# Loading the first unit's queries and keys from DRAM part by part, each part after its own store

## The chip, the cores and the metric

The kernel runs on the 8 cores of one Trainium2 chip. Each core has five engines with queues of their own: TensorE (PE), VectorE (DVE), ScalarE (ACT), GpSimd (POOL) and SyncE (SP), which here issues every DMA. A core's DMAs are carried out by 16 DMA engines. The cores don't exchange data: each works for itself and writes its own columns of the output. The metric is the device time in microseconds (us) of the slowest core.

## The reference, cut to what matters

A block of three layers on x of shape (2, 1024, 128): half a feed-forward layer on chosen tokens, causal attention with 16 heads of 8 dimensions, and the feed-forward layer again.

```python
x = x + 0.5 * _L0_ffn_ref(_layernorm(x), ...)
x = x + _L0_attn_ref(_layernorm(x), Wq, bq, Wk, bk, Wv, bv, Wo, bo)
x = x + 0.5 * _L0_ffn_ref(_layernorm(x), ...)

# _L0_attn_ref, with B, T, D = 2, 1024, 128 and H, hd = 16, 8
q, k, v = proj(Wq, bq), proj(Wk, bk), proj(Wv, bv)          # (B, H, T, hd)
q = q * cos + rotate_half(q) * sin
k = k * cos + rotate_half(k) * sin
scores = einsum('bhqd,bhkd->bhqk', q, k) / sqrt(hd)
attn = softmax(where(causal, scores, -inf))
out = einsum('bhqk,bhkd->bhqd', attn, v)
return einsum('btd,ed->bte', out.reshape(B, T, D), Wo) + bo
```

## The kernel before

Four cores share a batch element. Each computes attention for all 16 heads of its element and keeps 32 of the 128 output columns. Everything happens in one launch: the first feed-forward layer, attention, the last feed-forward layer.

**Parts.** Queries and keys are float32, and the scores are made with bf16 matmuls. So each is cut into `PARTS = 3` bf16 parts, high, middle and low, whose sum is the float32 value (p = 0, 1, 2). ACT makes parts 0 and 1 (`high`, `middle`, L995 and L1001); part 2 of the queries is made by POOL (`low`, L570) and that of the keys by DVE (`low`, L834). This is done for the first half of the tokens (h = 0, 512 tokens), then for the second (h = 1).

**The way through DRAM.** The parts stand in SBUF as `parts`, with one partition for each group of heads, dimension and head (128 in all). The score matmul needs another layout: 72 partitions, 3 x 8 x 3, over which it sums all nine products of a query part and a key part. The kernel goes through a scratch tensor in DRAM, `qk_scr` (`qk_parts` in the trace), of shape (queries or keys, half, 4 groups, 8 dimensions, 3 parts, 4 heads, 512 tokens). `store_part(h, which, p)` (L417) writes one part of one half for all groups. Then one group is read back:

- `load_queries(u, a)` (L396) fills partitions 24a to 24a + 23 of `q_set` (`q` in the trace) with part a: 8 rows of DRAM, each copied to three partitions.
- `load_keys(n, g)` (L389) fills the same three blocks of 24 partitions of `k_set` (`k`), each block with all 24 rows (8 dimensions x 3 parts) of the group, one DMA for a block.

A row is 4 heads x 512 tokens in bf16, 4 KB, so that each of these DMAs moves 24 rows, 96 KB.

**Units.** Attention is worked off in 8 units, (half of the queries, group of four heads), in the order (0,0), (0,1), (1,0), (1,1), ... Unit 0 needs the queries and the keys of half 0 and group 0 alone. A unit begins with 16 score tiles on PE (`score_tile`, L1068, psum<-k,q), whose row maxima DVE takes (`tile_max`, L861). Later come the transposed scores, the exponentials on ACT, and the products with the values (L1384). The order on all engines is written out by hand (`STEPS`, `BANKS`). The first tile of a unit waits for both of its semaphores, `keys_loaded` and `queries_loaded`, each at 16 times the number of DMAs.

**SP's queue around the change.** SP works in order, and a wait holds back all that is queued behind it. It runs twice through this, for h = 0 and h = 1:

```python
for p in range(PARTS):
    for which in range(2):
        store_part(h, which, p)
for which in range(2):
    sp.wait_ge(stored_parts[which][h], 16 * PARTS)
for u in (range(FIRST_LONG), range(FIRST_LONG, AHEAD))[h]:
    load_unit(u)
```

`load_unit` issues the unit's key loads, then its three query loads. For h = 0 these are units 0 and 1, for h = 1 unit 2.

Of the kernel before, what the change touches and what calls it, by code (L numbers as in the profile page):

```python
# [13 lines left out]
HD = D // H  # L14
# [9 lines left out]
TH = T // 2  # L24
# [9 lines left out]
HG = 4  # L34
G = H // HG
PARTS = 3
STACK = PARTS * PARTS * HD
# [10 lines left out]
FIRST_LONG = UNITS.index((1, 0))  # L48

AHEAD = 3  # L50
# [122 lines left out]
def build(nc, x_d, masks_d, pos_d, rw_d, rb_d, fqkv_d, fwo_d, fw1_d, fw2_d, ln1_d, ln2_d,  # L173
# [5 lines left out]
    with ctx:  # L179
        def sb(name, shape, dt=f32):  # L180
            return ctx.enter_context(nc.sbuf_tensor(name, shape, dt))

        def sem(name):
            return ctx.enter_context(nc.semaphore(name))
# [62 lines left out]
        parts = parts_cmp[:].rearrange("p (w n t) -> p w n t", w=2, n=PARTS)  # L247
# [33 lines left out]
        k_set = sb("k_set", [128, G, 2, HG, TH], bf16)  # L281
# [17 lines left out]
        qk_scr = nc.dram_tensor("qk_parts", (2, 2, G, HD, PARTS, HG, TH), bf16, kind="Internal").ap()  # L299
# [32 lines left out]
        hi_ready, rem_q_ready, rem_k_ready, mid_ready, low_q_ready, low_k_ready = (  # L332
            sem("hi_ready"), sem("rem_q_ready"), sem("rem_k_ready"), sem("mid_ready"), sem("low_q_ready"), sem("low_k_ready"))
        v_ps, v_ready = sem("v_ps"), sem("v_ready")
        stored_parts = [[sem(f"stored_parts{w}{h}") for h in range(2)] for w in range(2)]
        keys_loaded = [[sem(f"keys_loaded{h}{g}") for g in range(G)] for h in range(2)]
        queries_loaded = [sem(f"queries_loaded{u}") for u in range(len(UNITS))]
        shift_loaded = [sem(f"shift_loaded{u}") for u in range(len(UNITS))]
# [18 lines left out]
        def half(t, h):  # L357
            return t[:, HB * h:HB * h + HB]
# [7 lines left out]
        @block.sync  # L366
        def _(sp):
            def load(done, *pairs):
                for dst, src in pairs:
                    sp.dma_start(dst, src).then_inc(done, 16)  # L370

            for h in (1, 0):
                load(loaded_x[h], (half(xa, h), half(x_d, h)))
            load(loaded_r, (rw[:], rw_d.partition_broadcast(128)), (rb[:], rb_d.partition_broadcast(128)))
            load(loaded_p, (invf[:], invf_d.partition_broadcast(128)), (pos_i[:], pos_d))
            load(loaded_m, (masks[:], masks_d))
            load(loaded_f, (ln1[:], ln1_d), (ln2[:], ln2_d), (fqkv[:], fqkv_d), (fwo[:], fwo_d), (fw1[:], fw1_d), (fw2[:], fw2_d))
            load(loaded_a, (bv[:], bv_d.unsqueeze(0)), (bo[:], bo_d.partition_broadcast(128)),
                 (wqk[:], wqk_d), (bqk[:], bqk_d), (wv[:], wv_d), (wo[:], wo_d), (rope_c[:], rope_d))


            sp.wait_ge(minus_ready, 1)
            sp.dma_start(k_set[STACK:ROWS].rearrange("p g h j t -> p (g h j) t"),
                         minus_ones[STACK:ROWS].unsqueeze(1).to_broadcast([PARTS, G * 2 * HG, TH])).then_inc(minus_loaded, 16)

            def load_keys(n, g):

                for a in range(PARTS):
                    sp.dma_start(k_set[HD * PARTS * a:HD * PARTS * (a + 1), g, n].rearrange("p j t -> p (j t)"),  # L389
                                 qk_scr[1, n, g].rearrange("d p j t -> (d p) (j t)")).then_inc(keys_loaded[n][g], 16)  # L390

            def load_queries(u, a):

                h, g = UNITS[u]
                src = qk_scr[0, h, g, :, a].rearrange("d j t -> d (j t)")
                sp.dma_start(q_set[HD * PARTS * a:HD * PARTS * (a + 1), g, h].rearrange("p j t -> p (j t)"),  # L396
                             src.unsqueeze(1).to_broadcast([HD, PARTS, HG * TH])).then_inc(queries_loaded[u], 16)

            def load_unit(u):

                h, g = UNITS[u]
                for n in range(h + 1):
                    if (n, g) not in keys_sent:
                        keys_sent.append((n, g))
                        load_keys(n, g)
                for a in range(PARTS):
                    load_queries(u, a)

            keys_sent = []

            def store_part(h, which, p):
                cols = slice(TH * h, TH * h + TH)
                if p == 2:
                    sp.wait_ge((low_q_ready, low_k_ready)[which], h + 1)
                else:
                    sp.wait_ge((hi_ready, mid_ready)[p], 2 * h + which + 1)
                sp.dma_start(qk_scr[which, h, :, :, p].rearrange("g d j t -> (g d) j t"),  # L417
                             parts[:, which, p, cols]).then_inc(stored_parts[which][h], 16)


            for h in range(2):
                for p in range(PARTS):
                    for which in range(2):
                        store_part(h, which, p)
                for which in range(2):
                    sp.wait_ge(stored_parts[which][h], 16 * PARTS)
                for u in (range(FIRST_LONG), range(FIRST_LONG, AHEAD))[h]:
                    load_unit(u)


            for u, (h, g) in enumerate(UNITS):
                sp.wait_ge(st_taken, TAKEN_BEFORE["max", u, 0] + 1)
                sp.dma_start(q_set[STACK:ROWS, g, h].rearrange("p j (i c) -> p (j i) c", c=128),
                             shift[:, u % 2, :]).then_inc(shift_loaded[u], 16)
                if u + AHEAD < len(UNITS):
                    load_unit(u + AHEAD)

            sp.wait_ge(y_ready, 5)
            sp.dma_start(out_d, result[:]).then_inc(stored, 16)
            sp.wait_ge(stored, 16)  # L440
# [1065 lines left out]
```

## Time and profile before

| | us |
|---|---|
| median of 3 runs | 242.39 (241.95 to 242.86) |
| the profiled execution's own time | 242.1 |
| span in it, slowest core (core 6) | 240.4 |
| spans of the other cores | 238.2 to 239.8 |
| PE busy on core 6 | 215.7 (90%) |
| DVE busy | 177.6 (74%) |
| ACT busy | 128.3 (53%) |
| PE's only long wait for a load from `qk_parts` | 3.9 |

The span runs from a core's first instruction to its last; 1.7 us of the profiled execution lie outside it. Busy shares are means over stages of different kinds. The change touches one place, between the projections and the first score tiles, so that the stretch from about 61 to 83 us of the span is the one to look at. PE also fills gaps with matmuls whose results nobody reads (psum<-ones), and these count as busy.

### The profile page before, as it was taken

To read this page: it belongs to the slowest core of one execution; us is meant where nothing else is said; L and a number is where in the kernel's file an instruction comes from. 1 tells how busy PE (TensorE), PEld (TensorE's weight loads), DVE (VectorE), ACT (ScalarE), POOL (GpSimd) and SP (SyncE) were. 2 spreads that over 40 slices of the span, in tenths; PEclk is the share of its full clock that TensorE was granted. 3 is DMA by queue.
4 is the path that set the end of the run, shared out by engine and by line. 5 is a ranking of instruction groups with operands and counts; after the bars stand their busy time and mean duration, and the time that the engine had idled before them with its cause. 6 is when DMAs were issued, how large, how long until landed. Compare 5 with 4: busy or idle time off the path is not lost.

```text
span 240.4 us, 4993 instructions; the slowest of 8 cores (238.2 to 240.4 us)
## 1 busy us (share of the span) xinstructions
PE 215.7 (90%) x1775; PEld 117.7 (49%) x1784; DVE 177.6 (74%) x599; ACT 128.3 (53%) x303; POOL 68.5 (28%) x135
## 2 busy tenths in 40 slices
PE   6666999798876999999999999999999999789985
PEld 2326967563342433433344445445545565377672
DVE  6997687474865999999897787897840078886943
ACT  3630377313450044728867776875879953205931
POOL 4883280023572114140041023023115351005000
PEclk9995899999996799999999999999999999999999
DMA  3984000000236431305001001000000000000000
GB/s 98 267 189 156 0 3 3 0 0 0 87 128 188 135 123 55 98 1 151 1 3 51 3 1 52 3 0 5 0 5 3 3 1 3 0 0 3 1 3 22
DMA packets 6774, 11.08 MB, mean 46 GB/s; under 512 B 2172, under 2 KB 4572, under 8 KB 6493
## 3 DMA queue, kind: packets, MB, share of 16 engines
q1 hardware_dynamic: 6749, 10.76, 15.5%
q8 instruction: 14, 0.23, 0.4%
q14 instruction: 11, 0.09, 0.1%
HBM read 8.86 MB, written 1.70 MB: 44 GB/s over the span
## 4 chain that ended last, share of the span: by engine, by line
PE 41%; issue 7%; DVE 5%; POOL 2%; POOLq 0%; ACT 0%; DVEq 0%
PE psum L1068 26%; PE psum L1384 12%; PE psum L1398 1%; POOL rstd L514 1%; DVE stats L626 1%; DVE slots_t L675 1%; POOL shared L530 1%; DVE xa L882 1%; DVE parts_cmp L655 1%; PE psum L1404 0%; POOL base L536 0%; DVE slots_t L679 0%; DVE mv L630 0%; POOL base L537 0%; PE psum L1082 0%
## 5 line engine op out<-in xcount | busy, mean ns | idle before, releaser
L861 DVE CUSTOM_DVE_ANT_0 hidden<-psum,diagmask 128x128 bf16<-128x128 f32 (+7 forms) x128 | 89.0, 754 | 16.0 <-PE psum L1068 13.9
L1028 ACT ACTIVATE shared<-psum 128x512 f32<-128x512 f32 x144 | 74.9, 607 | 26.6 <-PE psum L1068 26.1
L1068 PE MATMUL psum<-k,q 72*128 72x512 bf16 (+1 forms) x192 | 50.4, 340 | 5.2 <-DMA q<-qk_parts 3.9
L1068 PE MATMUL psum<-q,k 75*128 75x512 bf16 (+2 forms) x192 | 45.5, 327 | 0.1
L1384 PE MATMUL psum<-shared,v 128*32 128x256 f32 (+1 forms) x640 | 37.8, 363 | 0.2 <-ACT rope_c L1045 0.2
L1068 PE MATMUL psum<-ones 128*128 128x512 bf16 x114 | 33.9, 410 | 2.4 <-DVE ones L789 2.1
L1068 PEld LDWEIGHTS psum<-k,q 72*128 72x128 bf16 x192 | 15.6, 100 | 29.8 <-DVE mx L861 15.2
L586 POOL TENSOR_SCALAR_AFFINE_SELECT shared<-shared 128x512 f32<-128x512 f32 x32 | 19.8, 635 | 31.0 <-ACT shared L1028 30.8
L1068 PEld LDWEIGHTS psum<-q,k 75*128 75x128 bf16 x192 | 16.4, 97 | 18.5 <-ACT shared L1028 6.3
L1384 PEld LDWEIGHTS psum<-shared,v 128*32 128x32 f32 x640 | 16.9, 109 | 16.1 <-issue 6.7
L597 POOL CAST max_of<-mx 128x16 bf16<-128x16 f32 x8 | 1.6, 196 | 63.1 <-DVE mx L861 54.9
L1068 PEld LDWEIGHTS psum<-ones 128*128 128x128 bf16 x122 | 11.9, 105 | 12.5 <-issue 3.8
L655 DVE SCALAR_TENSOR_TENSOR parts_cmp<-psum,xn,later 128x512 bf16<-128x512 f32 (+7 forms) x16 | 12.0, 811 | 0.7 <-PE psum L1082 0.7
L949 ACT ACTIVATE shared<-shared,nmx 128x127 f32<-128x127 f32 x32 | 12.3, 386 | 0.1
L521 POOL TENSOR_TENSOR rs<-ms,neghalf 128x1 f32<-128x1 f32 x4 | 2.3, 564 | 32.0 <-DVE ms L661 32.0
L908 ACT ACTIVATE xn<-xa,nmr,rstd 128x128 f32<-128x128 f32 x16 | 6.5, 482 | 8.4 <-POOL nmr L516 8.4
L514 POOL TENSOR_TENSOR rstd<-veps,neghalf 128x4 f32<-128x4 f32 x6 | 6.3, 1048 | 16.2 <-DVE veps L634 16.2
L861 DVE DVE_READ_ACCUMULATOR2_ANT mx<- 128x1 f32 x128 | 10.6, 83 | 0.0
L1068 PE MATMUL psum<-xn,slots_t 128*128 128x141 f32 x32 | 6.3, 371 | 4.2 <-DVE slots_t L675 4.2
L928 ACT ACTIVATE ht<-psum,ln 128x128 f32<-128x128 f32 x2 | 0.7, 367 | 17.0 <-PE psum L1180 17.0
L1039 ACT ACTIVATE shift<-psum 48x128 bf16<-48x128 f32 x8 | 2.1, 268 | 13.5 <-PE psum L1068 13.4
L1068 PE MATMUL psum<-shared,wqk 128*128 128x512 f32 x16 | 7.4, 603 | 2.0 <-ACT shared L985 2.0
(200 smaller groups left out, 306.9 us busy)
## 6 DMA issues: line engine op xcount, KB each, us to landing
k<-qk_parts SPq DMA_DIRECT2D x24, 96.0 KB
q<-qk_parts SPq DMA_DIRECT2D x24, 96.0 KB
qk_parts<-parts_cmp SPq DMA_DIRECT2D x12, 128.0 KB, 2.1
masks<-in_masks SPq DMA_DIRECT2D x1, 1024.0 KB, 8.0
rope_c<-in_rope SPq DMA_DIRECT2D x1, 1024.0 KB
xa<-in_x SPq DMA_DIRECT2D x2, 256.0 KB, 3.3
fw<-in_fw SPq DMA_DIRECT2D x2, 256.0 KB, 7.8
fwo<-in_fwo SPq DMA_DIRECT2D x1, 256.0 KB, 6.8
```

What stands on the lines that cost most here:

```text
L514: P.tensor_tensor(half(rstd, h), half(veps, h), neghalf[:, 0:HB], ALU.pow).then_inc(rstd_ready, 1)
L530: P.tensor_tensor(ktm[:, hs], kt[:].unsqueeze(1).to_broadcast([128, HG, 128]), headmask[:, hs].unsqueeze(2).to_broadcast([128, HG, 128]), ...
L586: last = P.affine_select(out=v, in_=v, compare_op=ALU.is_ge, fill=0.0, base=0, pattern=[[0, HG], [1, 128]], channel_multiplier=-1)
L626: V.bn_stats(stats[:, k], x[:, k]).then_inc(vec_step, 1)
L655: V.scalar_tensor_tensor(cmp[:, CMP_AT[k]:CMP_AT[k + 1]], wrow[:, 128 * k:T], xn[:, k, AUX_W:AUX_W + 1], later[:, 0:T - 128 * k], ALU.is_l ...
L675: V.tensor_scalar(slots_t[:, k], iota_row[:], rcol[:, k:k + 1], None, ALU.is_equal).then_inc(slots_t_ready, 1)
L861: V.tensor_tensor_reduce(out=junk_v[:, x % 3, 0:n], in0=psum[:, first_bank:first_bank + (n + 511) // 512].rearrange("p a c -> p (a c)")[:, ...
L908: last = A.activation(xn[:, k, 0:D], x[:, k], ACT.Identity, bias=nmr[:, k:k + 1], scale=rstd[:, k:k + 1])
L949: last = A.activation(prob[:, h, 0:KEEP], sc[:, h, 0:KEEP], ACT.Exp, bias=nmx[:, h:h + 1], scale=-1.0, accum_out=prob_sum[:, h:h + 1])
L1028: A.activation(p_buf[:, e % CHUNKS_KEPT, n * m:n * m + n, 0:512 // n], bank(BANK_OF["st", e, m][0]).rearrange("p (j q) -> p j q", j=n), AC ...
L1068: return M.matmul(out, w, m, start=start, stop=stop)
L1384: last = M.matmul(psum[VW * j:VW * j + VW, OUTPUT_BANK, q:q + hi - lo], v_set[:, kb, HG * g + j], p_buf[:, e % CHUNKS_KEPT, j, lo:hi], sta ...
```

## The change

The stores stay as they are, all six of a half issued one behind the other. For h = 0 the six loads of unit 0 are then issued in another order and shape. Each store has a semaphore of its own. The queries' part p is loaded after the queries' store of part p, then the keys' part p after the keys' store of part p. The query loads are the same DMAs as before. The key loads are cut differently: instead of one block of 24 partitions with all parts, a load now takes one part, 8 rows, and writes each of them to three partitions, p, p + 3, p + 6, ... up to 72. Unit 1's loads follow in the old shape. For h = 1 only the waits are written differently, and all six still stand ahead of unit 2's loads.

```diff
-        stored_parts = [[sem(f"stored_parts{w}{h}") for h in range(2)] for w in range(2)]
+        stored_parts = [[[sem(f"stored_parts{w}{h}{p}") for p in range(PARTS)] for h in range(2)] for w in range(2)]
...
+            def load_keys_part(n, g, p):
+
+                src = qk_scr[1, n, g, :, p].rearrange("d j t -> d (j t)")
+                sp.dma_start(k_set[p:STACK:PARTS, g, n].rearrange("p j t -> p (j t)"),
+                             src.unsqueeze(0).to_broadcast([PARTS, HD, HG * TH])).then_inc(keys_loaded[n][g], 16)
...
-            keys_sent = []
+            keys_sent = [(0, 0)]
...
                 sp.dma_start(qk_scr[which, h, :, :, p].rearrange("g d j t -> (g d) j t"),
-                             parts[:, which, p, cols]).then_inc(stored_parts[which][h], 16)
+                             parts[:, which, p, cols]).then_inc(stored_parts[which][h][p], 16)
...
-                for which in range(2):
-                    sp.wait_ge(stored_parts[which][h], 16 * PARTS)
-                for u in (range(FIRST_LONG), range(FIRST_LONG, AHEAD))[h]:
+                for p in range(PARTS):
+                    sp.wait_ge(stored_parts[0][h][p], 16)
+                    if h == 0:
+                        load_queries(0, p)
+                    sp.wait_ge(stored_parts[1][h][p], 16)
+                    if h == 0:
+                        load_keys_part(0, 0, p)
+                for u in (range(1, FIRST_LONG), range(FIRST_LONG, AHEAD))[h]:
                     load_unit(u)
```

The source of a key load is now a pattern of 3 copies x 8 rows with the copies outermost, and that of a query load is 8 rows x 3 copies with the rows outermost. The old key load walked 24 rows, one after another.

The order of SP's instructions before, from the last store of part 0 on (the numbers in a semaphore's name are queries or keys, 0 or 1, and the half):

```order
L417 DMA qk_parts<-parts_cmp 32x4x512 [waits mid_ready] x2
L417 DMA qk_parts<-parts_cmp 32x4x512 [waits low_q_ready]
L417 DMA qk_parts<-parts_cmp 32x4x512 [waits low_k_ready]
L389 DMA k<-qk_parts 24x2048 [waits stored_parts10,stored_parts00]
L389 DMA k<-qk_parts 24x2048 x2
L396 DMA q<-qk_parts 24x1x2048 x3
```

The same place on SP after the change (a third number is the part):

```order
L423 DMA qk_parts<-parts_cmp 32x4x512 [waits low_k_ready]
L402 DMA q<-qk_parts 24x1x2048 [waits stored_parts000]
L395 DMA k<-qk_parts 24x1x2048 [waits stored_parts100]
L402 DMA q<-qk_parts 24x1x2048 [waits stored_parts001]
L395 DMA k<-qk_parts 24x1x2048 [waits stored_parts101]
L402 DMA q<-qk_parts 24x1x2048 [waits stored_parts002]
L395 DMA k<-qk_parts 24x1x2048 [waits stored_parts102]
L389 DMA k<-qk_parts 24x2048 x3
```

The one wait for both last stores, ahead of all loads, has become six waits, each ahead of one load. The number of loads of unit 0 is six before and after. The last load is now one of keys. On PE, DVE, ACT and POOL the instructions and their order are the same.

## Rows read from the trace of the kernel before

**Rows 1.** The first line of the page: span of the slowest core.

```profile
span 240.4 us, 4993 instructions; the slowest of 8 cores (238.2 to 240.4 us)
```

**Rows 2.** PE in time order, core 6: start, length, work, idle before and releaser.

```profile
69.73 0.81 PE L1068 MATMUL psum<-ones 128*128 128x512 bf16 x3
74.48 1.55 PE L1068 MATMUL psum<-k,q 72*128 72x128 bf16 x6 [3.94 <-DMA q<-qk_parts]
```

**Rows 3.** SP's DMA issues in time order, core 6.

```profile
61.18 5.23 SPq L417 DMA_DIRECT2D qk_parts<-parts_cmp  x6
68.02 1.15 SPq L389 DMA_DIRECT2D k<-qk_parts  x3
69.21 2.19 SPq L396 DMA_DIRECT2D q<-qk_parts  x3
71.44 1.27 SPq L389 DMA_DIRECT2D k<-qk_parts  x3
72.75 2.04 SPq L396 DMA_DIRECT2D q<-qk_parts  x3
74.84 3.78 SPq L417 DMA_DIRECT2D qk_parts<-parts_cmp  x6
80.23 1.11 SPq L389 DMA_DIRECT2D k<-qk_parts  x3
81.39 2.12 SPq L396 DMA_DIRECT2D q<-qk_parts  x3
...
146.05 2.01 SPq L396 DMA_DIRECT2D q<-qk_parts  x3
```

**Rows 4.** First and last score tile by core (start us), cores 0, 2, 6, 7.

```profile
core 0 of [0, 1, 2, 3, 4, 5, 6, 7], span 238.4 us
L1068 PE MATMUL psum<-k,q x192: 217/377/631, 72.6 to 174.9; 72*128 72x512 bf16 x96, 72*128 72x128 bf16 x32, 72*128 72x256 bf16 x32, 72*128 72x384 bf16 x32
...
core 2 of [0, 1, 2, 3, 4, 5, 6, 7], span 239.0 us
L1068 PE MATMUL psum<-k,q x192: 216/377/634, 72.3 to 175.5; 72*128 72x512 bf16 x96, 72*128 72x128 bf16 x32, 72*128 72x256 bf16 x32, 72*128 72x384 bf16 x32
...
core 6 of [0, 1, 2, 3, 4, 5, 6, 7], span 240.4 us
L1068 PE MATMUL psum<-k,q x192: 217/378/634, 74.5 to 176.7; 72*128 72x512 bf16 x96, 72*128 72x128 bf16 x32, 72*128 72x256 bf16 x32, 72*128 72x384 bf16 x32
...
core 7 of [0, 1, 2, 3, 4, 5, 6, 7], span 238.2 us
L1068 PE MATMUL psum<-k,q x192: 216/377/634, 73.0 to 174.6; 72*128 72x512 bf16 x96, 72*128 72x128 bf16 x32, 72*128 72x256 bf16 x32, 72*128 72x384 bf16 x32
```

**Rows 5.** Stretches: length, engines' busy time, clock, share of 16 DMA engines, GB/s.

```profile
67.15:67.55 0.40, 0.40 (x5) 0.28 (x3) 0.40 (x1) 0.40 (x1) 0.00 (x0) 1.00 0.79 279
67.55:68.02 0.47, 0.47 (x2) 0.20 (x2) 0.20 (x1) 0.41 (x2) 0.23 (x1) 1.00 0.00 0
68.02:68.95 0.93, 0.93 (x5) 0.44 (x4) 0.44 (x1) 0.39 (x1) 0.92 (x1) 1.00 0.00 0
69.70:69.86 0.16, 0.13 (x1) 0.10 (x1) 0.00 (x0) 0.16 (x1) 0.16 (x1) 1.00 0.80 307
71.46:71.62 0.16, 0.00 (x0) 0.00 (x0) 0.00 (x0) 0.00 (x0) 0.16 (x1) 1.00 0.50 205
```

**Rows 6.** The same view, stretches around the three query loads of unit 7.

```profile
146.05:147.40 1.35, 1.35 (x40) 0.89 (x32) 0.98 (x3) 0.57 (x2) 0.64 (x1) 1.00 0.04 9
147.45:149.60 2.15, 2.12 (x24) 0.78 (x17) 1.11 (x3) 1.49 (x3) 0.00 (x0) 1.00 0.45 137
149.60:150.20 0.60, 0.60 (x4) 0.22 (x4) 0.60 (x1) 0.60 (x2) 0.00 (x0) 1.00 0.01 0
```

**Rows 7.** The same view, while unit 1's three query loads are all queued.

```profile
74.00:75.60 1.60, 1.12 (x5) 0.60 (x6) 0.82 (x5) 0.00 (x0) 0.00 (x0) 0.50 0.52 138
```

**Rows 8.** The same view, from unit 0's first tile to those of units 1 and 2.

```profile
74.48:82.27 7.79, 7.79 (x30) 3.58 (x30) 6.85 (x31) 0.00 (x0) 0.00 (x0) 0.61 0.53 173
82.27:88.87 6.60, 6.39 (x32) 2.32 (x32) 6.60 (x33) 1.57 (x4) 0.83 (x4) 1.00 0.39 120
```

## Prediction, made before the changed kernel ran

> **What bounds the kernel now.** I read the page first: the span of the slowest core, core 6, is 240.4 us [rows 1], PE is the busiest engine, and its list of waits has one entry for a DMA, 3.9 us, for a load of q. The view in time order shows where: PE finishes its filler matmuls at 70.54 and starts unit 0's first score tile at 74.48, released by a load from the scratch tensor [rows 2]. DVE, which takes the maxima, starts with that tile too. So in this place the path runs through SP's queue and the DMA engines, and nothing else is late.
>
> Next, SP's issues [rows 3]. The six stores of half 0 are issued by 61.18 + 5.23 = 66.41. SP then stands for 1.61 us until the last store has landed. It issues three key loads (0.38 us each) and three query loads (0.73 each) and is done at 71.40. PE starts 3.08 us later. These three pieces, 1.61 + 3.38 + 3.08 us, are all that the change can touch.
>
> Is a microsecond at the first tile a microsecond at the end? The cores answer that, as they start it at different times [rows 4]. From the first tile to the end of the span core 0 takes 165.8 us, core 2 166.7, core 6 165.9 and core 7 165.2. A spread of 1.5 us beside starts that differ by 2.2: I count it one to one.
>
> **The change, part by part.** *The wait goes.* At 66.41 the stores of parts 0 and 1 were issued long ago, and the first load can go out at about 66.46. When SP reaches the two part-2 waits it has issued four loads and it is about 69.2; the last stores had landed by 68.02 in the kernel before. None of the six waits should hold SP. Queued behind them are only unit 1's loads and the stores of half 1, which move up with the rest.
>
> *The issues.* Query loads stay at 0.67 to 0.73 each [rows 3]. The trace has no key load of the new shape. The old one, a plain walk over rows, costs 0.38; a query load, which like the new one has a source of copies and rows, 0.73. I take 0.70, as the shape is that of the queries; the ends are 0.38 and 0.73. Six loads end at 66.46 + 4.2 = 70.66, against 71.40. (With 0.38 for keys it would be 69.7.) So the issue gives back at most 1.7 us and likely 0.74, less than the wait that went.
>
> *How wide a load runs.* This is the term I think decides. While query data alone moves, 0.50 of the 16 DMA engines are busy at 205 GB/s: 8 engines at 25.6 GB/s each, or 0.16 us for a row of 4 KB. While key data alone moves, it is 307 GB/s, or 12 engines [rows 5]. The old key load walks 24 rows on both sides and gets 12. The query load walks 8 rows outermost at its source and 24 partitions at its destination and gets 8. Both are the largest number up to 16 that divides the outermost count of the two sides. And loads of one shape don't spread: while unit 1's three query loads were all in the queue, 0.52 of the engines were busy, the same 8 and not 16 [rows 7]. The new key load has 3 copies outermost at its source and 24 partitions at its destination. By the same reading it gets 3 engines, 8 rows each, where the old one put 2 on each of 12.
>
> The Trainium skill says the same for a case that no run here has yet shown: "DMA: Bandwidth & Descriptors", section "Rules for kernel authors", warns that a leading broadcast of c copies confines the whole DMA to c engines, and its section on why a semaphore goes up by 16 adds that these are the lowest-numbered ones. The 12 and the 8 above agree with it. By this rule the sum is the one that I make next; without it, with key loads as wide as the query loads, the sum is that of the first rival.
>
> *Moving the data.* If the three key loads take the same three engines, and these are among the queries' 8, each of them moves 3 x 8 rows of keys and 3 x 3 of queries, 33 rows, where the busiest engine had 3 x 2 + 3 x 3 = 15. At 0.16 us that is 5.3 us instead of 2.4. Between loads there is a pause: the three query loads of unit 7, with little else on the DMA engines, took 2.15 us for 9 rows [rows 6], 0.71 more than the rows, or 0.24 a load. They were issued 0.67 apart, so part of it may be waiting for the issue; of six such pauses I count half, 0.7 us, and get 6.0. The upper end is the crowded stretch: 138 GB/s over 8.3 engines [rows 7] is 16.6 GB/s each, 0.25 us a row, 8.1 us for 33. First data: unit 7's loads were issued from 146.05 and moved from 147.45 [rows 3, 6], 1.40 later (old key loads needed 0.93 [rows 5]). So data flows from 66.46 + 1.40 = 67.86, and the last row is through at 73.9.
>
> *From the last row to the first tile.* The last store's data ended at 67.55 and SP went on at 68.02, 0.47 later [rows 5]. That is the lower end. The upper end comes from the kernel before: its last query load was issued at 70.67, so its data ran until about 70.67 + 1.40 + 0.72 = 72.8, and PE began at 74.48, 1.7 later. I take 1.1, between them.
>
> *Sum.* 67.86 + 6.0 + 1.1 = 75.0, against 74.48: 0.5 us later. Of the 1.61 us of waiting that is saved, all and more is spent on three engines that carry the keys. The ends are 67.86 + 5.3 + 0.47 = 73.6 (0.9 us earlier) and 67.86 + 8.1 + 1.7 = 77.7 (3.2 later).
>
> *What is behind it.* Unit 1's loads are issued 0.74 earlier but stand behind the pile on the three engines, with 15 rows and six loads there: 15 x 0.16 + 6 x 0.24 = 3.8 us, through at 77.7, usable by 79.4. Unit 1's first maximum was taken at 82.27 [rows 8], so this is covered by some 3 us, and still by 0.8 at the slowest row. Half 1's stores (74.84 before, some 0.7 earlier now) put 8 KB on each engine, six of them about 2 us and 1.4 of pauses: 81.1 on the three, where SP before went on at 80.23. Unit 2's loads would then be 0.9 later; they were issued by 83.51, with PE's 3.08 on top usable at 86.6, and unit 2 began at 88.87 [rows 3, 8]. That covers it by 1.4. The clock I leave as it is: in the profiled execution PE stood still for 3.94 us, and the granted clock then was at its lower level, 1.2 GHz, for most of unit 0 (mean 0.61 up to unit 1, [rows 8]). A pause of 4.5 us would not change that.
>
> The profiled execution took 242.1, with core 6's span 1.7 below; 242.1 + 0.5 = 242.6. The median of the runs lies 0.29 above the profiled execution, so I forecast 242.9 for the median.
>
> **The rivals.** *Faster: key loads run wide.* If they take 8 engines, nothing piles up and issue is the limit. The last load is issued at 69.96, its data flows from 71.4, 0.72 for three rows and a pause, and 1.1 to 1.7 more: PE starts at 73.2 to 73.8, a gain of 0.7 to 1.3. Time 241.1 to 241.7. For it: nothing in the trace has the new shape. Against it: the 12 and the 8.
>
> *Slower: the pile moves at the crowded rate.* With 0.25 us a row on the three engines, 67.86 + 8.1 + 1.1 = 77.1, 2.6 later, 245.0. It ends more than 0.5% slower from 0.204 us a row, pauses included, as (75.7 - 67.86 - 1.1) / 33. For it: rows 7, where 8 engines had that rate with query loads queued on each other; on the three the rows of keys are queued just so, for longer, and all eight cores do it at nearly the same time. Against it: in rows 5 the same engines ran at 25.6 GB/s, and an 8-row load has fewer pauses for its rows than one with 3.
>
> *No change, by another way: each key load takes three other engines.* Then no engine has more than 17 rows, and the last load sets the time: 69.96 + 1.40 + 1.28 + 0.24 + 1.1 = 74.0, 0.5 earlier, 241.9. Rows 7 speaks against it, as the query loads kept to the same 8.
>
> That the change moves nothing at all I leave out: SP's wait of 1.61 us is real and stands ahead of PE's.
>
> **How the numbers follow.** About 0.5%, 1.2 us, can be told from no change here. The forecast, 242.9 with its own range of 241.6 to 243.6, gets 0.57; the wide loads 0.15, the crowded rate 0.22, the other engines 0.06. Faster by over 0.5% needs the upper end of the wide loads, or a smaller tail than I count: 0.10. Slower comes from nearly all of the crowded rate and the forecast's upper edge: 0.25. The rest, 0.65, is no change. A range from 241.2 to 244.8 leaves out a part of the wide loads and under half of the crowded rate.
>
> **What would show it.** In the profile of the changed kernel, SP's first load follows the last store at once, within 0.1 us, and the six loads are issued in about 4.2 us, every one at 0.6 to 0.75. While key data alone moves, about 0.19 of the DMA engines are busy, at 77 GB/s; if it is 0.50 or more, the first rival holds. From the first load's issue to PE's first tile it is 8 to 9 us (6.5 before), and PE waits 4 to 5 us, now for a load of k. Its idle time before unit 1's and unit 2's first tiles should not grow. The prediction is wrong in its main step if PE waits under 3 us, and wrong in its size if it waits over 6.

## The result, and the profile after

| | before | after |
|---|---|---|
| median of 4 runs, us | 242.54 (241.95 to 242.86) | 245.12 (244.34 to 245.95) |
| ratio | 1 | 1.0115 [1.0084, 1.0146] |
| profiled execution, its slowest core | 242.1, core 6 | 244.34, core 2 |
| first tile after the end of the last store's issue, mean of 8 cores (range) | 8.10 (7.43 to 8.62) | 10.71 (10.37 to 11.34) |
| first tile to the end of the span | 165.2 to 166.7 | 165.7 to 166.1 |

The change made the kernel 1.15% slower, 2.6 us. The forecast was 242.9, its range ended at 244.8. What came was the time of the rival "the pile moves at the crowded rate", 245.0. In the mean of the cores the first tile comes 2.61 us later after the last store, and from there to the end the time is what it was. In some executions of the kernels below, the kernel before among them, the cores of a die have a lower granted clock and the time is 255 us or more, and the times and first tiles given here are those of the other executions and cores. "After the last store" below always means: start of the first score tile less the end of the last store's issue, from the rows of SP and PE of a core.

The page's first line, against [rows 1]:

```profile
span 242.6 us, 5003 instructions; the slowest of 8 cores (240.8 to 242.6 us)
```

PE in time order on core 2, from its last fillers to the first tile, against [rows 2]:

```profile
69.31 1.03 PE L1079 MATMUL psum<-ones 128*128 128x512 bf16 x4
76.67 1.55 PE L1079 MATMUL psum<-k,q 72*128 72x128 bf16 x6 [6.34 <-DMA k<-qk_parts]
```

PE waits 6.34 us instead of 3.94, and now for a load of k; over 6 us was what the prediction named as the sign of a wrong size. The tile comes 2.19 us later than on core 6 before, and the span is 2.2 us longer. All of the loss is made ahead of this tile, as the last row of the table shows.

SP's issues on core 2, against [rows 3]:

```profile
60.98 4.90 SPq L423 DMA_DIRECT2D qk_parts<-parts_cmp  x6
65.92 0.73 SPq L402 DMA_DIRECT2D q<-qk_parts  x1
66.70 0.74 SPq L395 DMA_DIRECT2D k<-qk_parts  x1
67.48 0.68 SPq L402 DMA_DIRECT2D q<-qk_parts  x1
68.21 0.70 SPq L395 DMA_DIRECT2D k<-qk_parts  x1
68.95 0.68 SPq L402 DMA_DIRECT2D q<-qk_parts  x1
69.67 0.70 SPq L395 DMA_DIRECT2D k<-qk_parts  x1
70.42 1.25 SPq L389 DMA_DIRECT2D k<-qk_parts  x3
71.71 2.08 SPq L402 DMA_DIRECT2D q<-qk_parts  x3
73.83 3.79 SPq L423 DMA_DIRECT2D qk_parts<-parts_cmp  x6
80.89 1.12 SPq L389 DMA_DIRECT2D k<-qk_parts  x3
```

The wait of 1.61 us is gone: the first load is issued 0.04 us after the last store. All six are issued by 70.37, 4.49 us after the stores, where before it took 4.99. None of the six waits holds SP. And still the tile starts 10.75 us after the first load's issue, where it was 6.46.

The DMA engines on core 2 in stretches, against [rows 5] and [rows 7]; the last two columns are the share of the 16 DMA engines and GB/s, the one before them the granted clock:

```profile
67.40:68.40 1.00, 1.00 (x3) 0.24 (x3) 0.24 (x2) 0.75 (x2) 0.80 (x1) 1.00 0.43 90
68.40:69.40 1.00, 1.00 (x9) 0.99 (x10) 0.90 (x1) 0.61 (x2) 0.36 (x1) 1.00 0.37 53
69.70:70.30 0.60, 0.60 (x3) 0.10 (x1) 0.23 (x1) 0.60 (x2) 0.60 (x1) 1.00 0.19 75
72.90:73.60 0.70, 0.00 (x0) 0.00 (x0) 0.00 (x0) 0.00 (x0) 0.50 (x1) 0.55 0.73 176
74.40:76.00 1.60, 0.00 (x0) 0.00 (x0) 0.00 (x0) 0.00 (x0) 0.00 (x0) 0.50 0.69 232
```

In 69.70:70.30 a share of 0.19 at 75 GB/s is three engines at 25 GB/s: a key load alone, as narrow as feared. The other rows show where the time goes. In 68.40:69.40 six engines are busy at 9 GB/s each, so that a row takes 0.46 us in the mean, nearly three times its 0.16. In 72.90:73.60 twelve engines are busy at 15 GB/s each: unit 1's loads now run beside the last loads of unit 0.

From the first tile to unit 1, against the first of [rows 8]:

```profile
76.67:84.40 7.73, 7.73 (x29) 3.57 (x30) 6.71 (x31) 0.00 (x0) 0.00 (x0) 0.58 0.42 133
```

The mean clock, 0.58, is close to that of before, 0.61. Unit 1's first maximum is taken 7.66 us after unit 0's (84.63 less 76.97), unit 2's 6.60 after that, as in [rows 8]. Neither unit became late.

### The profile page after: what moved, and what is told of

Read it like the earlier page. It is cut to its first block, busy times and chain, and to the rows that moved or that the text cites. A ratio compares the mean times of both kernels' runs of the same rounds, so it can differ in the third digit from the quotient of the medians.

```text
span 242.6 us, 5003 instructions; the slowest of 8 cores (240.8 to 242.6 us)
## 1 busy us (share of the span) xinstructions
PE 215.9 (89%) x1784; PEld 116.2 (48%) x1784; DVE 175.1 (72%) x599; ACT 128.3 (53%) x303; POOL 68.9 (28%) x135
## 4 chain that ended last, share of the span: by engine, by line
PE 44%; DVE 6%; ACT 2%; issue 2%; POOL 1%; DVEq 0%
PE psum L1079 28%; PE psum L1395 12%; ACT shared L960 2%; DVE parts_cmp L666 2%; PE psum L1409 1%; POOL rstd L525 1%; DVE stats L637 1%; DVE slots_t L686 1%; PE psum L1167 1%; DVE xa L893 1%; PE psum L1415 0%; DVE slots_t L690 0%; PE psum L1175 0%; DVE mv L641 0%; PE psum L1093 0%
## 5 line engine op out<-in xcount | busy, mean ns | idle before, releaser
L1079 PE MATMUL psum<-ones 128*128 128x512 bf16 x122 | 37.3, 420 | 2.1 <-DVE ones L800 2.1
L1093 PE MATMUL psum<-ident,xn 128*128 128x128 f32 x16 | 3.5, 355 | 7.0 <-DVE xn L659 7.0
```

The lines of the kernel that those rows point to most:

```text
L1079: return M.matmul(out, w, m, start=start, stop=stop)
L1093: last = M.transpose(columns_of(h, k), xn[:, HB * h + k, AUX_W:AUX_W + 1].to_broadcast([128, 128]), ident[:])
```

## The experiments

Each kernel is compared with the kernel before on the same chip. The edits are against the changed kernel where nothing else is said, and `...` marks what is cut from them.

### Is it the width of the key loads or the early start?

**Only narrow, only early.** Two halves of the change. The first keeps the narrow key loads but issues all six behind the waits, keys first as before:

```diff
                 for p in range(PARTS):
                     sp.wait_ge(stored_parts[0][h][p], 16)
-                    if h == 0:
+                    sp.wait_ge(stored_parts[1][h][p], 16)
+                if h == 0:
+                    for p in range(PARTS):
+                        load_keys_part(0, 0, p)
+                    for p in range(PARTS):
                         load_queries(0, p)
...
```

The second loads the queries early by part and keeps the wide key loads, behind the keys' stores:

```diff
                     if h == 0:
                         load_queries(0, p)
+                for p in range(PARTS):
                     sp.wait_ge(stored_parts[1][h][p], 16)
-                    if h == 0:
-                        load_keys_part(0, 0, p)
+                if h == 0:
+                    load_keys(0, 0)
```

> The other half alone: all six loads wait for all six stores and go keys first, queries after, as before; but the keys are loaded by parts, 3 copies outermost. Theory: three engines again carry 33 rows of 4 KB, 8 us or so, and now begin 1.6 us later than in the change; first tile 11 to 12.5 us after the last store's issue, time 246 to 247. Rival (the early, alternating order costs): first tile as before, 8 to 8.8 us, time 242.5 to 243.2.

> Half of the change alone: unit 0's query loads go out part by part right behind the stores, as in the change; its keys come in the old shape (24 rows on 12 engines, three loads) behind them, once the keys' three stores have landed. Theory (the three-engine key loads cost the time, the early order is good): six issues of 3 x 0.70 + 3 x 0.38 end 3.4 us after the last store's issue, data 0.93 after an issue, so the first tile stands 5.5 to 6.5 us after the last store's issue (8.1 before, 10.8 in the changed kernel); PE waits 1.5 to 2.5 us; time 1.7 to 2.5 below before, about 240.3. Rival (issuing loads early, beside the stores, is what costs): first tile no earlier than before, time 242.5 or more.

Narrow keys late: first tile 11.14 to 12.53 us after the last store, mean 11.79; there is one time, 246.26, beside 241.92 to 244.91 of the kernel before. The strip of GB/s on core 2 from 65 to 72 us, in 40 slices:

```profile
GB/s 263 345 141 41 328 328 53 0 0 0 0 0 0 0 0 0 0 0 70 0 70 0 0 0 70 70 70 94 94 94 70 70 70 70 94 140 70 117 164 257
```

After the stores come zeros (SP's wait and the way to the first data) and then some 70 to 94 GB/s for two microseconds: three engines. The narrow shape without the early start loses more than the change does.

Queries early: on cores 4 and 5 the tile came 7.31 and 7.65 us after the last store, and the one time was 241.72. So no loss, but 0.6 us gained at the tile where 1.6 to 2.6 were expected. Core 4 in stretches:

```profile
66.50:67.50 1.00, 1.00 (x3) 0.24 (x3) 0.24 (x2) 0.68 (x2) 0.87 (x1) 1.00 0.60 74
67.50:68.50 1.00, 1.00 (x9) 0.94 (x10) 0.83 (x1) 0.69 (x2) 0.28 (x1) 1.00 0.28 49
69.50:70.50 1.00, 0.00 (x0) 0.00 (x0) 0.72 (x1) 0.46 (x1) 1.00 (x2) 1.00 0.86 193
```

The early loads move at 8 to 11 GB/s for each busy engine, and when all are in the queue 14 engines share 193 GB/s.

**One key load on three engines.** The three key loads become a single one of 72 rows, with the copies outermost, ahead of the queries and behind the waits.

```diff
...
+                if h == 0:
+                    src = qk_scr[1, 0, 0].rearrange("d p j t -> (d p) (j t)")
+                    sp.dma_start(k_set[0:STACK, 0, 0].rearrange("p j t -> p (j t)"),
+                                 src.unsqueeze(0).to_broadcast([PARTS, HD * PARTS, HG * TH])).then_inc(keys_loaded[0][0], 16)
...
```

> Keys of unit 0 in one DMA of 3 copies x 24 rows, 24 rows on each of three engines, ahead of the three query loads, all behind the six stores as before. It tells a slow row from a pause at the edge of each load. If rows go at 0.16 us and the pauses are what stretched 33 rows to some 8 us, the keys are through 3.9 us after their first data, and the first tile comes 9 to 9.8 us after the last store's issue, 243.5 to 244.3. If a row on the three engines takes 0.25 us, 6 us for the keys, 11.3 to 12.3 us, 246 to 246.7.

First tile 12.24 us after the last store (11.62 to 13.07), ratio 1.0154 [1.0049, 1.026]. Beside the kernel before, only the key loads differ here: the rows go to the same 72 partitions in the same order and behind the same waits. Two issues fewer don't help, and the stride of 3 with which the change writes its partitions isn't needed for the loss; the width decides.

**The change with wide key loads.** Each key load of the change is cut into three of 8 rows without copies, which run on 8 engines.

```diff
-                             src.unsqueeze(0).to_broadcast([PARTS, HD, HG * TH])).then_inc(keys_loaded[n][g], 16)
+                for a in range(PARTS):
+                    lo = HD * PARTS * a
+                    sp.dma_start(k_set[lo + p:lo + HD * PARTS:PARTS, g, n].rearrange("p j t -> p (j t)"),
+                                 src).then_inc(keys_loaded[n][g], 16)
```

> The change with each key load cut into its three copies: nine DMAs of 8 rows, 8 partitions each, on 8 engines, in the same alternating order and to the same partitions, a stride of 3 apart. Theory: no engine carries more than 9 + 9 rows, so the issue is the limit: 3 x 0.70 + 9 x 0.38 = 5.5 us, first tile 7.5 to 8.3 us after the last store's issue, time 242 to 242.6; with 0.65 for an issue, 9.5 to 10 us, 244.2. Rival (the order, or the stride of the written partitions, costs): 10 us or more even where the issues take 0.38.

SP's issues on core 2:

```profile
65.03 0.73 SPq L404 DMA_DIRECT2D q<-qk_parts  x1
65.80 1.97 SPq L397 DMA_DIRECT2D k<-qk_parts  x3
...
71.19 1.90 SPq L397 DMA_DIRECT2D k<-qk_parts  x3
```

Nine key loads at 0.60 to 0.67 us end at 73.09, 8.1 us after the last store, and the tile comes 9.99 after it (9.90 to 10.19); one time, 245.74. That is 2.1 us after the last key load's issue, so SP's issue has become the limit. An 8-row load costs nearly as much to issue as a 24-row one with copies (0.68 to 0.74 on core 2 in the change). So this run doesn't give the width alone; the halves above do.

### What made the pile slower than forecast?

**Unit 1's loads out of the way.** The change, the single narrow load, and the kernel before, each with unit 1's loads behind the second half's stores. The edit of the change:

```diff
+                if h == 1:
+                    load_unit(1)
...
-                for u in (range(1, FIRST_LONG), range(FIRST_LONG, AHEAD))[h]:
-                    load_unit(u)
+                if h == 1:
+                    for u in range(FIRST_LONG, AHEAD):
+                        load_unit(u)
```

> The change, but unit 1's six loads are issued behind the second half's stores, so that they don't run beside unit 0's. Theory now (the three engines carry 33 rows, and a row takes 0.25 us instead of 0.16 because unit 1's loads are moved beside them, to the same partitions): rows near 0.16, first tile 8.8 to 9.6 us after the last store's issue (10.4 to 11.3 in the change), time 243 to 244. Rival (three engines are slow with this access by themselves, whoever runs beside): 10.3 us or more, time 244.5 or more.

> One key DMA of 3 copies x 24 rows on three engines, then the queries, with unit 1's loads behind the second half's stores. If a row on the three takes 0.16 us once it is left alone, the keys are through 3.9 us after their first data and the first tile comes 9.3 to 10.3 us after the last store's issue (11.6 to 13.1 with unit 1's loads beside). If a row takes 0.25 us anyway: 11.5 us or more.

> The kernel before with nothing but unit 1's loads moved behind the second half's stores. If loads beside each other slow each other: first tile 7.2 to 7.7 us after the last store's issue (7.4 to 8.6 before, mean 8.1), time 241.8 to 242.2. If not: 8.1, 242.5.

| first tile after the last store, mean (range), us | unit 1's loads in their place | behind the second half's stores |
|---|---|---|
| the change | 10.71 (10.37 to 11.34) | 9.74 (9.42 to 10.16) |
| one narrow key load | 12.24 (11.62 to 13.07) | 10.92 (10.56 to 11.67) |
| the kernel before | 8.10 (7.43 to 8.62) | 7.58 (7.25 to 7.97) |

The change with unit 1 later has ratio 1.008 [1.0053, 1.0107], the single load one time of 244.43. Both first tiles lie between the two theories put down for them (9.74 between 9.6 and 10.3, 10.92 between 10.3 and 11.5): unit 1's loads are a part of the lost time and not all of it. Unit 1's loads stand behind unit 0's in SP's queue, and yet take 1.0 us from the change, 1.3 from the single load and 0.5 from the kernel before. For the kernel before it doesn't pay, 1.0056 [1.0034, 1.0079]: from the first tile to the end it is 166.5 to 168.9 us there, as unit 1 waits (on core 2 PE stands 1.77 us for its queries). In the change, whose first tile is late, that is free (165.2 to 166.3).

**Are the early loads slow because they follow the stores?** The change with unit 1 later once more, same loads, same order, but all behind the waits for the six stores.

```diff
                 for p in range(PARTS):
                     sp.wait_ge(stored_parts[0][h][p], 16)
+                    sp.wait_ge(stored_parts[1][h][p], 16)
-                    if h == 0:
-                        load_queries(0, p)
-                    sp.wait_ge(stored_parts[1][h][p], 16)
-                    if h == 0:
-                        load_keys_part(0, 0, p)
+                if h == 0:
+                    for p in range(PARTS):
+                        load_queries(0, p)
+                        load_keys_part(0, 0, p)
```

> The changed kernel's six loads in its own order (queries, keys, queries, keys, ...) and its narrow key shape, but all behind the waits for all six stores; unit 1's loads behind the stores of the second half, as in the run of the change with unit 1 later. The pair differs in the early start alone. Time from the last store's issue to the first tile, 9.4 to 10.2 us with the early start (mean 9.7). Theory A (the early start gives back what SP's wait took, 1.6 us): 11.3 us or more. Theory B (loads that follow the stores at once stand in their first rows for what they save): 10.2 to 10.6 us, and their first rows no longer than 0.3 us here.

First tile 11.42 us after the last store (10.95 to 11.86), 1.68 later than with the early start; one time, 244.68. From the first load's issue to the tile it is 9.70 us in the mean of the cores, and 9.70 with the early start too. Theory B falls: the narrow loads take equally long with the early start and without it, and the early start gives back all of SP's wait. Core 2 in stretches:

```profile
68.50:69.50 1.00, 0.44 (x3) 0.00 (x0) 0.84 (x1) 1.00 (x3) 1.00 (x2) 1.00 0.37 45
70.10:70.60 0.50, 0.00 (x0) 0.00 (x0) 0.00 (x0) 0.00 (x0) 0.50 (x1) 1.00 0.20 82
73.00:74.60 1.60, 0.00 (x0) 0.00 (x0) 0.00 (x0) 0.00 (x0) 0.00 (x0) 0.62 0.64 230
```

The slow stretch, six engines at 8 GB/s each, is here as well, 2.4 us after the first issue, when all stores had long landed. It lies where the second and third load start. What it is stays open.

### A version that is faster

**Queries early, unit 1 moved back.** Wide keys, queries early by part, and unit 1's loads behind all six stores of the second half:

```diff
+                if h == 1:
+                    load_unit(1)
```

Or behind its first two, inside the loop that stores:

```diff
+                    if h == 1 and p == 0:
+                        load_unit(1)
```

> Queries early and keys in the old shape, with unit 1's loads behind the second half's stores. If unit 1's loads are what held unit 0's back in the run with early queries alone (first tile 7.3 to 8.0 us after the last store's issue, where 5.5 to 6.5 was expected): 6.2 to 7.0 us, time 240.8 to 241.6, unit 1 not late. If it is the long first rows of loads that follow the stores at once: 7.2 us or more, time 242 or so.

> As queries early with unit 1 later, but unit 1's loads stand right behind the second half's stores of part 0, not behind all six. First tile 7.0 to 7.4 us after the last store's issue, unit 1's loads issued 2.4 us earlier, so the first tile to the end back at 165.2 to 166.2 us; time 241.2 to 241.9. If unit 1's loads were not what was late in the earlier run, 241.9 to 242.3 as there.

Behind all six: first tile 7.07 us after the last store (6.89 to 7.22), ratio 0.9975 [0.9958, 0.9992], with part given back, as from the first tile to the end it is 165.9 to 166.8. Behind the first two: 7.12 (6.62 to 8.02), to the end 165.2 to 166.2, and ratio 0.9956 [0.993, 0.9982], median 241.5. That is the lowest ratio of all kernels here, 1 us below the kernel before, though the two intervals overlap. How much of it queries early alone would give isn't settled, as that kernel has only one time. PE on core 4 of the last run, whose last store was issued by 67.15:

```profile
73.77 1.42 PE L1083 MATMUL psum<-k,q 72*128 72x128 bf16 x6 [2.53 <-DMA k<-qk_parts]
```

**Unit 1 right behind unit 0's data.** SP waits until unit 0's loads have landed, issues unit 1's, then the second half's stores.

```diff
+                    sp.wait_ge(queries_loaded[0], 16 * PARTS)
+                    sp.wait_ge(keys_loaded[0][0], 16 * PARTS)
+                    load_unit(1)
```

In a second run, also unit 0's shift rows, a small DMA that its transposed scores need, are issued ahead of unit 2's loads:

```diff
+                if h == 1:
+                    load_shift(0)
```

> Queries early by part, keys in the old wide shape behind their stores; SP then waits until unit 0's loads have landed, issues unit 1's loads, and only then the stores of the second half. Nothing else moves beside unit 0's loads. If both unit 1's loads and the second half's stores cost rate there: first tile 6.3 to 6.9 us after the last store's issue (7.1 with the stores beside it, 8.1 before), unit 1 not late, time 240.8 to 241.8. If the stores beside it cost nothing: 7.1 us and 241.8 to 242.2. If unit 1 is late by it, the first tile to the end is over 166.5 us and the gain is gone.

> As the run with unit 1's loads ahead of the second half's stores, but the DMA of unit 0's shift rows is issued ahead of unit 2's loads instead of behind them. In that run the rows were ready at 80.1 us on core 4 and issued at 83.0, PE stood for 2.34 us, the granted clock fell to its lower level from 86.2 to 117.0, and the span was 251.4; where PE stood for 1.3 us the clock stayed up and the span was 238.6 to 240.6. Theory A (that pause alone brought the clock down): no PE wait for the shift rows, no stretch at the lower clock after unit 0, first tile 6.7 to 7.2 us after the last store's issue, from there to the end 165.2 to 166.5 us, time 240.8 to 242.0. Theory B (the loads in this order disturb something else): the lower stretch is there again, and the time is over 250.

The first tile came early (6.71 to 7.73 and 6.70 to 7.22 us after the last store). In the first run nothing moves beside unit 0's loads, and the mean, 7.01, is close to the 7.07 with the second half's stores beside them: the stores cost next to nothing there. And yet the kernels were far slower, in every execution: 253.4 us or more in the first run, ratio 1.0477 [1.0437, 1.0516], and 256.6 us or more in the second. PE on cores 0 and 4 of the first run, after unit 0's maxima, and then the same stretch on both cores:

```profile
85.56 0.82 PE L1084 MATMUL psum<-q,k 75*128 75x512 bf16 x3 [1.32 <-DMA q<-shift]
...
85.87 1.15 PE L1084 MATMUL psum<-q,k 75*128 75x512 bf16 x3 [2.34 <-DMA q<-shift]
```

```profile
core 0 of [0, 1, 2, 3, 4, 5, 6, 7], span 238.6 us
86.20:117.00 30.80, 29.87 (x243) 11.72 (x241) 28.86 (x61) 19.28 (x39) 6.60 (x16) 1.00 0.23 70
...
core 4 of [0, 1, 2, 3, 4, 5, 6, 7], span 251.4 us
86.20:117.00 30.80, 30.80 (x158) 11.07 (x155) 18.47 (x37) 11.07 (x21) 6.01 (x15) 0.50 0.14 42
```

On core 0 PE stood for 1.32 us, the clock stayed at 2.4 GHz, and the span was 238.6. On core 4 it stood for 2.34, the clock was 1.2 GHz for the next 30.8 us, in which the trace has 158 PE instructions instead of 243, and the span was 251.4. The eight cores of that execution fall into the same two groups: three stood for 1.15 to 1.34 us and kept the clock, five stood for 1.64 to 2.34 us and had 27 to 31 us at 1.2 GHz. With the shift rows moved ahead, that wait is gone, but unit 2's loads are late instead. PE on core 0 of the second run:

```profile
88.23 0.69 PE L1091 MATMUL psum<-k,q 72*128 72x512 bf16 x2 [2.98 <-DMA q<-qk_parts]
```

The clock fell again (1.2 GHz from 87.9 to 146.0, span 264.2), and so it did on all eight cores, after pauses of 2.98 to 3.80 us and for 24 to 58 us. So the run doesn't decide between its two theories: the pause was removed and another took its place, with the same consequence. That the pause brings the clock down is what both runs agree with; it isn't shown, as a run in this order without any pause was not made. Nor does the pause explain by itself how long the clock stays down. In the kernel before with unit 1 later, PE on core 2 stood for 1.77 us at the start of unit 1, and the clock was at its lower level for 3.4 us only:

```profile
80.73 0.22 PE L1070 MATMUL psum<-k,q 72*128 72x128 bf16 x1 [1.77 <-DMA q<-qk_parts]
```

```profile
80.90:84.30 3.40, 3.40 (x12) 1.32 (x9) 2.21 (x10) 0.00 (x0) 0.28 (x2) 0.51 0.34 94
84.30:90.00 5.70, 5.49 (x28) 1.94 (x28) 4.89 (x23) 1.74 (x5) 0.00 (x0) 1.00 0.28 81
```

## Why the prediction missed, step by step

- **The wait goes, the issues cost 0.70 us each, none of the six waits holds SP**: as forecast (0.04 us after the last store; 0.68 to 0.74 each).
- **Three engines**: as forecast, 0.19 of the engines at 75 GB/s against 0.19 and 77. In the trace the keys' semaphore rises three times from the DMA engines for each of the narrow loads, the queries' eight times. By the Trainium skill, "DMA: Bandwidth & Descriptors", section "Rules for kernel authors", a leading broadcast of c copies, c under 16, confines a DMA to at most c engines. The row of 75 GB/s and the run with narrow keys late agree.
- **Moving the data: the step that failed, in its size.** It was put at 6.0 us with an upper end of 8.1, followed by 1.1 from the last row to the tile. Measured on core 2 are 9.25 us from the first data, 67.42, to the tile, not 7.1. The keys' last semaphore rose at 76.43; with the 0.47 of [rows 5] from data to semaphore the moving took 8.5 and the tail 0.7. Two things were missed, and the landings of the three key loads tell them apart. On core 2 they came at 71.28, 73.74 and 76.43. In the mean of the cores the first third of the 33 rows took 3.2 us (less the same 0.47) and the other two 2.6 each, where the sum has 2.0. With unit 1's loads later it was 3.2 and 2.1, and with all six loads behind the stores as well 3.1 and 2.2. The first thing missed is unit 1's loads. I let them "stand behind the pile", but their rows run on the other engines at the same time and the three are slowed: 1.0 us, by the run with unit 1 later. The second is the start of the loads, 1.2 us. I counted 0.7 us for six pauses; with unit 1's loads out of the way (the second half's stores in their place) the tile still came 9.70 us after the first issue, where the sum has 8.5, and the first third is where it shows, with the slow stretch at 8 to 9 GB/s an engine in the second microsecond of data. So 33 rows took 0.26 us each, pauses included, not 0.18.
- **The rival that came true** had its time, 245.0, and its rate, 0.25 us a row. Its reason was only in part right: it had key rows queued on each other as the cause, but 72.90:73.60 has the low rate with twelve engines busy, and key loads alone ran at 25 GB/s an engine. That its sum came out so close is luck in part: its 8.1 for the moving was too low and its 1.1 for the tail too high.
- **One to one, and units 1 and 2 covered**: as forecast. The later tile is in the time in full. But the reason given for it, a spread of cores, holds for the first tile only: where PE stood for 2.34 us some 12 us later, against 1.32 on another core, the span was 12.8 us longer, with the clock at 1.2 GHz for 30.8 us.
- **The range and the chances.** The range ended 0.3 us too low, and slower had 0.25. Had the pile been priced at the crowded rate that [rows 7] showed for 8 engines, and unit 1's six loads been put beside it, the likeliest case would have been the right one.

What stays open is the slow stretch at the start. The Trainium skill, on the same page, section "Latency and other measured facts", gives a latency of DRAM of 0.2 us on average and 2 us at high load. The slow rows, 0.46 us in the mean, lie between the two, and no run here tells whether the load on DRAM is their reason.

## What to carry to other kernels

Before a load is issued earlier, read how many DMA engines its new shape gets: here, removing a wait of 1.6 us didn't pay for cutting the keys from twelve engines to three. Count what else will be on the DMA engines in that stretch, also what is queued behind, and move that first: with the old wide keys, queries early and unit 1's loads put back, the same idea gained 0.4%. And follow every DMA that such a move pushes back to the wait it ends in, as in two runs here pauses of 1.6 to 3.8 us, made that way, were followed by 24 to 58 us of TensorE at 1.2 GHz.

## What the runs showed of the hardware that was not expected

- A load of 8 rows costs SP nearly as much issue time (0.60 to 0.67 us) as one of 24 rows with copies (0.64 to 0.75); the plain walk over 24 rows in the old key load is cheap (median 0.36, 0.30 to 0.46 on core 6 before).
- Among the first loads there is a stretch of one or two microseconds in which rows are slow: 8 to 11 GB/s for each busy engine, in the change, with queries early, and with all stores landed, against 25 GB/s while a key load runs alone.
- With 11 to 14 engines busy with loads of units 0 and 1 the whole reached 176 to 232 GB/s, while single stretches with 8 or 12 engines had 205 and 307 [rows 5].
- After pauses of 1.64 to 2.34 us at about 83 to 88 us, five cores of one execution had the granted clock at 1.2 GHz for 27 to 31 us, with PE busy all through it on core 4 (30.80 of 30.80 us); three cores with 1.15 to 1.34 us kept 2.4 GHz.
